# First-layer terms of a graph network taken in row form, with the cube of the step matrix on the other side

## The chip, the cores and the metric

The kernel runs on one core of a Trainium2 chip. Its time is the device time of one execution in microseconds; three timed executions of the kernel before gave 1275.62, 1276.42 and 1278.59 us, a median of 1276.42. The profile is that of one further execution, whose instructions span 1274.9 us.

## What is computed

A residual stack of four graph layers over x (16 batches, 512 nodes, 128 features), with one adjacency matrix (512 x 512). Ahead of each layer stands a layer norm and a ReLU, and its result is added to x. The change concerns layer 0, an ODE layer of eight Euler steps:

```
h = x0 @ fc_in_w.T + fc_in_b
for 8 steps:  f = 0.5 * sigmoid(alpha) * (adj @ h - h) + h @ w_eff - h + x0
              h = h + f / 8
```

Each step is linear: h becomes M h + h V + x0/8, where M acts on the nodes and V on the features. The kernel expands the eight steps into a sum over powers of M, sum over k = 0..8 of M^k (x0 R_k), plus a bias of the same kind, and takes it as three terms by Horner: G0 + M^3 (G1 + M^3 G2), where G_j = sum over q = 0, 1, 2 of (M^q x0) R_(3j+q) + bias. Layer 1 is attention with a mask by the adjacency matrix (scores, softmax over 512 nodes, product with the values), layer 2 a normalised graph convolution with two batch norms, layer 3 two graph convolutions and four short LSTMs.

## The kernel before, in words

Products run in float32r; each operand is held as a high part and a low part, and one product is three matmuls (hi x hi, hi x lo, lo x hi; lines 42 to 44, `split_matmul`). ScalarE makes the high part from PSUM, VectorE the low part (the difference to the high part).

A setup stage (up to 53.4 us) builds M, M^2, M^3 (the tiles m, ah_t, at), the nine matrices R (128 x 128 each), and the bias rows. Then layers 0 and 1 run in nine turns over pairs of batches: turn i has layer 0 of pair i (`zero`) and layer 1 of pair i-1 (`one`), in one order written out by hand for each engine (`turn`, lines 653, 766, 831, 993). So turn 0 has layer 0 alone, turns 1 to 7 both, and turn 8 layer 1 alone, beside preparations of layer 2. Each engine takes its instructions strictly in that order and waits on semaphores. Layer 0 has three PSUM banks in rotation, filled 18 times in a turn: fill f waits until f-3 is drained (`a_slot`, `a_drained`). Layer 1 has four (`c_slot`, `b_drained`).

In a turn, layer 0 transposes x0 (fills 0 and 1), makes M x0 and M^2 x0 for both batches (fills 2 to 5), and has x_t = M^q x0 with the features on the partitions, three powers by two batches by 512 nodes. Then, for j = 2, 1, 0, `g_term` (line 588) makes G_j in the transposed form: R is stationary, x_t moves with 512 columns, three powers by three matmuls for each batch; for j = 1 and 0 the products with M^3 accumulate in the same bank, with the previous term's rows (`g_rows`) stationary and M^3 moving. VectorE adds the bias (`g_full_of`, line 864), TensorE transposes the sum back to rows (`g_transposes`, line 604, eight transposes of 128 x 128), and ScalarE and VectorE split it again (`g_round`, `g_rest`); after j = 0 VectorE adds the rows to X (`residual`, line 879).

Layer 1 in the same turn: transposes, projection, transposes back, then for each batch four score products (`score`), on VectorE edges, mask and maximum (`softmax`, line 912), on ScalarE the exponentials, on TensorE 16 transposes of the probabilities (`probs_transposes`, which waits for all four exponentials, line 635), their split (`round_probs`, `rest_of_probs`), the product with the values (`attend`), VectorE's copy of it (`attention`) and four transposes (`out_transposes`). TensorE's order in a middle turn is: x0 transposes, powers, layer 1's input and projection, G2, transposes, scores of batch 0, G1 with M^3, probabilities of batch 0, transposes of G1, scores of batch 1, attention of batch 0, G0 with M^3, output of batch 0, probabilities of batch 1, transposes of G0, attention and output of batch 1.

GpSimd does the reciprocal square roots of the norms and adds layer 1's bias to X (`add_b`). A DMA queue (SP) loads x and parameters ahead and is not touched.

Of the kernel before, what the change touches and what calls it, by code (L numbers as in the profile page):

```python
# [12 lines left out]
P = 128  # L13
# [22 lines left out]
def as_f32(ap):  # L36
    return ap.bitcast(F32)
# [151 lines left out]
def phase_a(nc, sb, sb_split, sem, passed, bank_a, bank_b, X, ident, pow_half, m_t, scratch, rows_sum, ln2, layer2,  # L189
# [7 lines left out]
    with ctx:  # L197
# [6 lines left out]
        g_full = scratch[:, 8:8 + PAIR, :]  # L204
        rows = scratch[:, 10:12, :].rearrange("p a n -> p (a n)").rearrange("p (k b d) -> p k b d", k=KT, b=PAIR)
        g_bias = scratch[:, 12:12 + SPLIT, :]
        out_t = scratch[:, 15, :]
# [25 lines left out]
        with ExitStack() as tmp:  # L233
# [11 lines left out]
            powers = sb(tmp, "powers", [P, STEPS + 1, 2 * D + 1])  # L245
            r_sum = sb(tmp, "r_sum", [P, STEPS + 1, D])
            r_bias = sb(tmp, "r_bias", [P, STEPS + 1])
            m_rows = sb(tmp, "m_rows", [P, KT, N])
            m_split = sb_split(tmp, "m_split", [P, KT, N])
# [9 lines left out]
            u_filled, link_s, r_hi = sem("u_filled"), sem("setup_link"), sem("r_hi")  # L259
            r_full, w_hi = sem("r_full"), sem("w_l1_hi")  # L260
# [58 lines left out]
            def _(pe):  # L319
# [6 lines left out]
                def v_round(i):  # L326
# [5 lines left out]
                    pe.matmul(bank[:, 2 * D:2 * D + 1], v_i, fcb_col[:, :], start=True, stop=True).then_inc(v_filled, 1)  # L332
# [29 lines left out]
                for f in range(KT, 3 * KT):  # L362
                    m_fill(f)
                    if f == 2 * KT:
# [6 lines left out]
                        last.then_inc(u_filled, 1)  # L371

            @block.vector
            def _(dve):
# [16 lines left out]
                for k in range(KT):  # L391
# [3 lines left out]
                    if k == 0:  # L395
# [4 lines left out]
                        dve.tensor_scalar(wd_t[:, :], bank_b[2][:, 0:D], d_col[:, 0:1], None, ALU.mult).then_inc(v_drained, 1)  # L400
                dve.wait_ge(v_filled, 2)
# [8 lines left out]
                def v_drain(i):  # L410
                    dve.wait_ge(v_filled, i + 3)
                    dve.tensor_copy(powers[:, i, :], bank_b[i % 2][:, 0:2 * D + 1]).then_inc(v_drained, 1)
# [6 lines left out]
                def add_power(i):  # L419
# [4 lines left out]
                    dve.tensor_scalar(r_bias[:, k:k + 1], powers[:, i, 2 * D:2 * D + 1], c, None, ALU.mult)  # L424
# [16 lines left out]
                for f in range(KT, 3 * KT):  # L441
# [17 lines left out]
                    if f == 2 * KT:  # L459
                        dve.wait_ge(u_filled, 1)  # L460
                        for j in range(SPLIT):
                            k = SPLIT * j
                            last = dve.tensor_scalar(g_bias[:, j, :], bank_b[2][:, :], r_bias[:, k + 1:k + 2], r_bias[:, k:k + 1],
                                                     ALU.mult, ALU.add)
                        link(last)
                        for j in range(SPLIT):
                            k = SPLIT * j
# [5 lines left out]
                    if f == 2 * KT + 2:  # L473
                        rest_of_x0(dve, 0)
# [1366 lines left out]
```

## Time and profile before

| what | us |
|---|---|
| three timed runs, median | 1276.42 (1275.62 to 1278.59) |
| span of the profiled execution | 1274.9 |
| setup | 0 to 53.4 |
| first turn (layer 0 of pair 0 alone) | 53.4 to 93.9 |
| a middle turn | 61.1 to 61.4 |
| last turn (layer 1 of pair 7 alone) and end of the stage | 522.3 to 577 |
| layers 2 and 3 | 577 to 1274.9 |

Over the span TensorE is busy 90%, its weight loads 72%, VectorE 70%, ScalarE 45%, GpSimd 12%. In the trace PE is TensorE's matmul queue and PEld its weight loads, DVE is VectorE, ACT ScalarE, POOL GpSimd. A timeline row gives the start, the duration, engine, line of the kernel, operation, output and inputs with their shapes, how many instructions were merged, and in brackets how long the engine had been idle and who released it. Matmuls overlap: the distance of two starts is what one costs. The tile Y is the scratch memory in which scores, probabilities and the sums of G lie.

### The profile page before, as it was taken

Reading aid. Unit: us, or ns where it says so; the run is one execution under the profiler, and the core shown is the slowest. Engines: PE = TensorE matmul, PEld = TensorE weight load, DVE = VectorE, ACT = ScalarE, POOL = GpSimd, SP = SyncE. Lnnn points to the kernel's source line nnn. Section 1 sums busy time; section 2 is a strip of 40 time slices with the busy share of each in tenths; the row PEclk is TensorE's granted clock in tenths of the full one; section 3 lists DMA queues with packets and bytes.
Section 4 is the critical chain, followed back from the end, with each engine's and each line's share of the span. In section 5 each row is a group of like instructions: output and inputs, shape, how many; then the busy total and the mean of one; then the engine's idle time right before and its main releaser. Section 6 shows DMA issues by size and latency. Waiting matters only on the chain. (4 is left out here: it accounts for less than half of the span.)

```text
span 1274.9 us, 17309 instructions
## 1 busy us (share of the span) xinstructions
PE 1141.7 (90%) x5405; PEld 917.2 (72%) x5405; DVE 896.8 (70%) x2156; ACT 574.6 (45%) x1109; POOL 148.1 (12%) x154
## 2 busy tenths in 40 slices
PE   6899999999999999859955698999899989998997
PEld 5777777777777778747843585688568866886686
DVE  6736767677777767698879867657775677566556
ACT  2324353635353534343556535443544454435443
POOL 0001020101102010100024010110111110110011
PEclk9999999999999999888989898999999989999898
DMA  6000000000000000000000300001000100000001
GB/s 174 9 1 1 1 0 0 0 0 0 0 0 0 0 1 0 1 1 1 0 1 1 67 1 1 1 1 34 0 0 0 33 0 0 0 16 17 1 1 34
DMA packets 27543, 12.56 MB, mean 10 GB/s; under 512 B 7152, under 2 KB 26480, under 8 KB 27504
## 3 DMA queue, kind: packets, MB, share of 16 engines
q1 hardware_dynamic: 27504, 12.09, 3.7%
q8 instruction: 19, 0.31, 0.1%
q14 instruction: 20, 0.16, 0.0%
HBM read 7.89 MB, written 4.19 MB: 9 GB/s over the span
## 5 line engine op out<-in xcount | busy, mean ns | idle before, releaser
L1535 ACT ACTIVATE s_gates<-bank_b,gate_bias 128x512 f32<-128x512 f32 (+2 forms) x156 | 75.8, 564 | 55.1 <-PE bank_b L1627 54.8
L1535 ACT ACTIVATE s_gates<-bank_a,gate_bias 128x512 f32<-128x512 f32 (+2 forms) x156 | 75.7, 564 | 53.7 <-PE bank_a L1627 53.6
L165 POOL TENSOR_TENSOR ln_rstd<-ln_var,pow_half 128x8 f32<-128x8 f32 (+1 forms) x24 | 39.4, 1641 | 504.9 <-DVE ln_var L159 504.9
L1724 DVE TENSOR_TENSOR s_c<-s_c,s_gates 128x256 f32<-128x256 f32 (+2 forms) x48 | 42.4, 884 | 77.0 <-ACT s_gates L1535 77.0
L868 DVE TENSOR_TENSOR Y<-bank_a,Y 128x512 f32<-128x512 f32 x48 | 33.0, 688 | 87.9 <-PE bank_a L44 87.9
L1571 POOL TENSOR_TENSOR s_gates<-s_gates 128x256 f32<-128x256 f32 (+2 forms) x48 | 44.9, 935 | 396.4 <-ACT s_gates L1535 396.4
L1740 DVE TENSOR_TENSOR s_h_hi<-s_tc,s_gates 128x512 fp32r<-128x512 f32 (+2 forms) x88 | 50.5, 574 | 51.0 <-ACT s_tc L1538 51.0
L1538 ACT ACTIVATE s_tc<-s_c 128x512 f32<-128x512 f32 (+2 forms) x88 | 45.2, 514 | 86.2 <-DVE s_c L1727 52.0
L741 ACT ACTIVATE Y<-Y,neg_max 128x512 f32<-128x512 f32 x64 | 46.1, 721 | 79.0 <-DVE neg_max L909 76.9
L173 ACT ACTIVATE Y<-X,ln_shift,ln_rstd 128x128 f32 (+1 forms) x128 | 51.0, 482 | 34.9 <-POOL ln_shift L167 34.9
L572 PE MATMUL bank_b<-ident,Y 128*128 128x128 f32 x320 | 46.8, 283 | 15.4 <-DVE Y L929 8.3
L572 PE MATMUL bank_a<-ident,Y 128*128 128x128 f32 x384 | 54.1, 277 | 5.6 <-ACT Y L173 2.5
L42 PE MATMUL bank_a<-x_t_hi,R_hi 128*128 128x512 f32 x144 | 57.1, 397 | 0.0
L44 PE MATMUL bank_a<-x_t_hi,R_lo 128*128 128x512 f32 x144 | 57.0, 396 | 0.0
L43 PE MATMUL bank_a<-x_t_lo,R_hi 128*128 128x512 f32 x144 | 56.9, 395 | 0.0
L44 PE MATMUL bank_b<-s_h_hi,wih_t_lo 128*128 128x256 f32 (+2 forms) x120 | 55.1, 459 | 0.0
L43 PE MATMUL bank_b<-s_h_lo,wih_t_hi 128*128 128x256 f32 (+2 forms) x120 | 55.1, 459 | 0.0
L44 PE MATMUL bank_a<-s_h_hi,wih_t_lo 128*128 128x256 f32 (+2 forms) x120 | 55.0, 458 | 0.0
L43 PE MATMUL bank_a<-s_h_lo,wih_t_hi 128*128 128x256 f32 (+2 forms) x120 | 54.9, 458 | 0.0
L42 PE MATMUL bank_b<-s_h_hi,wih_t_hi 128*128 128x256 f32 (+2 forms) x120 | 54.8, 457 | 0.0
L42 PE MATMUL bank_a<-s_h_hi,wih_t_hi 128*128 128x256 f32 (+2 forms) x120 | 54.6, 455 | 0.0
L572 PEld LDWEIGHTS bank_b<-ident,Y 128*128 128x128 f32 x320 | 38.2, 145 | 21.7 <-DVE Y L929 11.9
(378 smaller groups left out, 3362.7 us busy)
## 6 DMA issues: line engine op xcount, KB each, us to landing
X<-in_x_dram SPq DMA_DIRECT2D x16, 256.0 KB, 4.7
out_dram<-X SPq DMA_DIRECT2D x16, 256.0 KB, 2.6
adj_rows<-in_adj_dram SPq DMA_DIRECT2D x1, 1024.0 KB, 5.9
lstm_raw<-in_L_gnn_Whh_dram SPq DMA_DIRECT2D x1, 768.0 KB, 7.9
w_raw<-in_L_gnn_W_dram SPq DMA_DIRECT2D x2, 128.0 KB, 2.2
wg_raw<-in_L_gnn_Wg_dram SPq DMA_DIRECT2D x2, 64.0 KB, 5.3
bg_raw<-in_L_gnn_bg_dram SPq DMA_DIRECT2D x2, 64.0 KB, 3.6
w_raw<-in_L_gnn_w_dram SPq DMA_DIRECT2D x1, 64.0 KB, 5.2
```

What stands on the lines that cost most here:

```text
L42: pe.matmul(out, w.hi, x.hi, start=start, stop=False, skip_group_check=shared)
L43: pe.matmul(out, w.hi, x.lo, start=False, stop=False, skip_group_check=shared)
L44: return pe.matmul(out, w.lo, x.hi, start=False, stop=stop, skip_group_check=shared)
L165: pool.tensor_tensor(rstd, self.var[:, :], pow_half[:, :], ALU.pow).then_inc(self.has_rstd, 1)
L173: last = act.activation(self.rows[:, k, b, :], self.tile(X, pair, k, b), ACT.Identity, bias=self.of_tile(self.shift, n, t), scale=self.of_ ...
L572: last = pe.transpose(bank[:, k * P:(k + 1) * P], tile, ident[:, :])
L741: act.activation(probs[:, nt, :], scores[:, nt, :], ACT.Exp, bias=neg_max[:, b, nt:nt + 1], scale=-1.0, accum_out=row_sum[:, b, nt:nt + 1] ...
L1535: act.activation(s.gates[:, g, 0:width], s.banks[g][:, 0:width], ACT.Tanh if g == CELL else ACT.Sigmoid, bias=gate_bias[:, p - 1, g:g + 1] ...
L1538: act.activation(s.tc[:, 0:width], s.c[:, 0:width], ACT.Tanh).then_inc(s.has_tc, 1)
L1571: pool.tensor_tensor(s.gates[:, CELL, 0:width], s.gates[:, INPUT, 0:width], s.gates[:, CELL, 0:width], ALU.mult).then_inc(s.added, 1)
L1724: dve.tensor_tensor(c, c, s.gates[:, FORGET, 0:width], ALU.mult).then_inc(s.kept, 1)
L1740: dve.tensor_tensor(hi, tc_w, o_w, ALU.mult).then_inc(s.h_hi, 1)
```

## The change

The operands of G change sides: a 128-node block of x_t is stationary and three matrices of R move at once (R_q, R_(3+q), R_(6+q); 3 x 128 = 384 columns), so that one bank gets G0, G1 and G2 of one block and one batch in rows (`g_terms`; eight fills for four blocks and two batches). VectorE adds the bias, which is now laid out by node block and column, into `g_all`. The products with M^3 have blocks of M^3 stationary and the rows z of both batches moving (256 columns, `cubes`). z takes the memory of x_t for the powers 2 and 1, once the G terms are done. GpSimd adds G0 to X (`first_terms`), VectorE adds the last M^3 product to X (`residual`). No transposes of G remain. On TensorE the first block of G stands where G2 stood; the other three follow the scores of batch 0, the first M^3 stage stands behind the scores of batch 1, the second behind the probabilities of batch 1. On VectorE the bias sums of the last six fills stand one ahead of each step of the softmax of batch 0, the first M^3 sums ahead of steps 4 and 5 of the softmax of batch 1, and the low parts of z behind each softmax. On ScalarE the roundings of z stand behind the exponentials of either batch, and the next pair's normalisation behind the roundings of the probabilities. The setup makes the new bias: a product with the bias repeated over 128 columns in each power round, eight transposes, and eight sums of 384 columns. In the last turn only memory names change.

```diff
+            if f == 2 * KT + 2:
+                pe.wait_ge(has_u_rows, 1)
+                for q in range(2):
+                    for k in range(KT):
+                        last = pe.transpose(bank_b[q][:, k * P:(k + 1) * P], u_rows[:, q, k * P:(k + 1) * P], ident[:, :])
+                last.then_inc(u_filled, 1)
...
+                dve.wait_ge(u_filled, 2)
+                for q in range(2):
+                    last = dve.tensor_copy(u_cols[:, q, :], bank_b[q][:, :].rearrange("p (k n) -> p k n", k=KT)[:, :, 0])
+                link(last)
+                for k in range(KT):
+                    last = dve.scalar_tensor_tensor(terms(g_bias[:, k, :]), thirds(r_bias, 1), u_cols[:, 0, k:k + 1],
+                                                    thirds(r_bias, 0), ALU.mult, ALU.add)
+                link(last)
+                for k in range(KT):
+                    dve.scalar_tensor_tensor(terms(g_bias[:, k, :]), thirds(r_bias, 2), u_cols[:, 1, k:k + 1],
+                                             terms(g_bias[:, k, :]), ALU.mult, ALU.add)
...
-g_rows = sb_split(ctx, "g_rows", [P, PAIR, KT, D])
+z = [x_t[:, 2 - stage, :, :].view("p b n -> p (b n)").view("p (k b e) -> p k b e", k=KT, b=PAIR) for stage in range(2)]
...
+POWERS, CUBES, RESIDUAL = 6, 14, 16
+Z_FULL_AT = (4, 5)
...
-        def g_term(i, j):
...
+        def g_terms(i, blocks):
+            pe.wait_ge(a_drained, A * i + POWERS + A_BANKS)
+            for k in blocks:
+                for b in range(PAIR):
+                    bank = a_slot(i, POWERS + PAIR * k + b)
+                    for q in range(SPLIT):
+                        last = split_matmul(pe, terms(bank[:, 0:SPLIT * D]), x_t[:, q, b, k * P:(k + 1) * P],
+                                            Split(thirds(R.hi, q), thirds(R.lo, q)), q == 0, q == SPLIT - 1)
+                    last.then_inc(a_filled, 1)
+
+        def cubes(i, stage):
+            for h in range(2):
+                bank = a_slot(i, CUBES + 2 * stage + h)
+                if h == 0:
+                    pe.wait_ge(z_lo, 4 * i + 2 * stage + 2)
+                for n in range(2):
+                    m = 2 * h + n
                     for k in range(KT):
-                        last = split_matmul(pe, bank[:, :], g_rows[:, b, k, :], m_t[3][:, k, :], False, k == KT - 1)
+                        last = split_matmul(pe, bank[:, n * PAIR * D:(n + 1) * PAIR * D], m_t[3][:, k, m * P:(m + 1) * P],
+                                            z[stage][:, k, :, :].view("p b e -> p (b e)"), k == 0, k == KT - 1)
                 last.then_inc(a_filled, 1)
-
...
-                g_term(i, 2)
+                g_terms(i, range(0, 1))
             if one:
                 h_transposes(j)
-            if zero:
-                g_transposes(i, 2)
-            if one:
                 score(j, 0)
             if zero:
-                g_term(i, 1)
+                g_terms(i, range(1, KT))
             if one:
                 probs_transposes(j, 0)
-            if zero:
-                g_transposes(i, 1)
-            if one:
                 score(j, 1)
             if final:
                 weight_transposes()
                 dinv_by_column()
+            if zero:
+                cubes(i, 0)
             if one:
                 attend(j, 0)
             if final:
                 adj_transposes(range(SCALED, SCALED + 2))
-            if zero:
-                g_term(i, 0)
             if one:
                 out_transposes(j, 0)
                 probs_transposes(j, 1)
             if final:
                 adj_transposes(range(SCALED + 2, SCALED + KT))
             if zero:
-                g_transposes(i, 0)
+                cubes(i, 1)
...
-        def g_round(i, j):
-            for b in range(PAIR):
-                a_round(i, 8 + 4 * (SPLIT - 1 - j) + b, 0, g_rows.hi[:, b, :, :].rearrange("p k d -> p (k d)"))
+        def z_round(i, stage):
+            for h in range(2):
+                act.wait_ge(a_drained, A * i + (CUBES if stage == 0 else CUBES + h + 1) + A_BANKS)
+                act.activation(z[stage].hi[:, 2 * h:2 * h + 2, :, :], of_pair(g_all, h, 2 - stage), ACT.Copy).then_inc(a_hi, 1)
...
+            if one:
+                exponentials(j, 0)
             if zero:
-                g_round(i, 2)
-            if one:
-                exponentials(j, 0)
+                z_round(i, 0)
+            if one:
+                round_probs(j, 0)
             if ahead:
                 ln0.normalise(act, X, i + 1, i + 1)
                 act.wait_ge(a_filled, A * i + 6)
                 round_x0(act, i + 1)
-            if one:
...
             if final:
                 weights_round()
             if one:
                 exponentials(j, 1)
+            if zero:
+                z_round(i, 1)
...
+        def first_terms(i):
+            pool.wait_ge(a_drained, A * i + CUBES + A_BANKS)
+            xs = X[:, :, bass.ds(PAIR * i, PAIR), :]
+            pool.tensor_tensor(xs, xs, g_all[:, :, :, 0:D], ALU.add).then_inc(has_g0, 1)
...
-        def g_full_of(i, j):
-            for b in range(PAIR):
-                f = 6 + 4 * (SPLIT - 1 - j) + b
+        def g_full_of(i, k, b):
+            f = POWERS + PAIR * k + b
+            if f == POWERS:
+                wait_some(dve, has_g0, i)
+            dve.wait_ge(a_filled, A * i + f + 1)
+            dve.tensor_tensor(g_all[:, k, b, :], banks_0[f % A_BANKS][:, 0:SPLIT * D], g_bias[:, k, :], ALU.add).then_inc(a_drained, 1)
+
+        def z_full(i, h):
+            f = CUBES + h
+            dve.wait_ge(a_filled, A * i + f + 1)
+            of = of_pair(g_all, h, 1)
+            dve.tensor_tensor(of, banks_0[f % A_BANKS][:, :].rearrange("p (k b e) -> p k b e", k=2, b=PAIR), of,
+                              ALU.add).then_inc(a_drained, 1)
+
+        def z_rest(i, stage):
+            for h in range(2):
+                dve.wait_ge(a_hi, A_SPLITS * i + 6 + 2 * stage + h + 1)
+                part = z[stage][:, 2 * h:2 * h + 2, :, :]
+                dve.tensor_tensor(part.lo, of_pair(g_all, h, 2 - stage), as_f32(part.hi), ALU.subtract).then_inc(z_lo, 1)
+
+        def residual(i):
+            dve.wait_ge(has_g0, i + 1)
+            for h in range(2):
+                f = RESIDUAL + h
                 dve.wait_ge(a_filled, A * i + f + 1)
-                dve.tensor_tensor(g_full[:, b, :], banks_0[f % A_BANKS][:, :], g_bias[:, j, :], ALU.add).then_inc(a_drained, 1)
...
+                xs = X[:, 2 * h:2 * h + 2, bass.ds(PAIR * i, PAIR), :]
+                dve.tensor_tensor(xs, banks_0[f % A_BANKS][:, :].rearrange("p (k b e) -> p k b e", k=2, b=PAIR), xs,
...
-        def softmax(j, b):
+        def softmax(j, b, between):
             for step in range(KT + 2):
+                between(step)
...
-                g_full_of(i, 2)
+                for b in range(PAIR):
+                    g_full_of(i, 0, b)
             if one:
                 for b in range(PAIR):
                     c_rest(j, 4 + b, 4 + b, hn_t.hi[:, b, :], hn_t.lo[:, b, :])
-            if zero:
-                g_rest(i, 2)
             if final:
                 adj_rest(range(A_BANKS, KT))
-            if one:
-                softmax(j, 0)
+
+            def more_terms(step):
+                if zero:
+                    g_full_of(i, 1 + step // PAIR, step % PAIR)
+
+            def more_cubes(step):
+                if zero and step in Z_FULL_AT:
+                    z_full(i, Z_FULL_AT.index(step))
+
+            if one:
+                softmax(j, 0, more_terms)
+            else:
+                for step in range(PAIR * (KT - 1)):
+                    more_terms(step)
             if final:
                 degrees()
             if zero:
-                g_full_of(i, 1)
+                z_rest(i, 0)
             if one:
                 rest_of_probs(j, 0)
-            if zero:
-                g_rest(i, 1)
             if final:
                 diagonal()
             if one:
-                softmax(j, 1)
+                softmax(j, 1, more_cubes)
+            else:
+                for step in Z_FULL_AT:
+                    more_cubes(step)
+            if zero:
+                z_rest(i, 1)
             if final:
                 weights_rest()
             if one:
                 scaled(range(0, 2))
             if ahead:
                 rest_of_x0(dve, i + 1)
-            if zero:
-                g_full_of(i, 0)
```

## Rows read from the trace of the kernel before

In a row of the stretches the columns are the stretch, its length, then for PE, PEld, DVE, ACT and POOL the busy time and the number of instructions, then the granted clock, the DMA share and GB/s.

**Rows 1.** TensorE, VectorE, ScalarE, GpSimd busy by stretch: first turn, one middle turn.
```profile
53.40:93.90 40.50, 39.10 (x182) 31.52 (x183) 15.02 (x36) 10.01 (x19) 1.85 (x2) 1.00 0.04 7
...
216.39:277.56 61.17, 58.45 (x293) 47.40 (x293) 44.57 (x131) 27.25 (x59) 8.04 (x8) 1.00 0.00 0
```

**Rows 2.** TensorE in order of time, middle turn: R products, then transposes.
```profile
233.41 0.39 PE L42 MATMUL bank_a<-x_t_hi,R_hi 128*128 128x512 f32 x1
233.64 0.40 PE L43 MATMUL bank_a<-x_t_lo,R_hi 128*128 128x512 f32 x1
...
237.62 0.60 PE L572 MATMUL bank_a<-ident,Y 128*128 128x128 f32 x4
238.06 0.60 PE L572 MATMUL bank_b<-ident,Y 128*128 128x128 f32 x4
```

**Rows 3.** TensorE in order of time, start of the first turn.
```profile
53.49 1.06 PE L572 MATMUL bank_a<-ident,Y 128*128 128x128 f32 x8 [1.85 <-DVEq L1069]
...
70.85 0.63 PE L572 MATMUL bank_a<-ident,Y 128*128 128x128 f32 x4 [0.44 <-DVE Y L868]
```

**Rows 4.** TensorE in order of time, LSTM stage: 256 columns gapped, then contiguous.
```profile
1107.04 0.42 PE L43 MATMUL bank_a<-s_h_lo,wih_t_hi 128*128 128x256 f32 x1
1107.28 0.42 PE L44 MATMUL bank_a<-s_h_hi,wih_t_lo 128*128 128x256 f32 x1
...
1110.16 0.28 PE L1624 MATMUL bank_a<-s_h_hi,whh_t_lo 128*128 128x256 f32 x1
1110.28 0.28 PE L1623 MATMUL bank_a<-s_h_hi,whh_t_hi 128*128 128x256 f32 x1
```

**Rows 5.** VectorE in order of time, middle turn: power rests, then softmax of batch 0.
```profile
232.37 1.28 DVE L861 TENSOR_TENSOR x_t_lo<-bank_a,x_t_hi 128x512 fp32r<-128x512 f32 x2
...
242.82 0.68 DVE L899 TENSOR_TENSOR Y<-bank_a,adj_rows 128x512 f32<-128x512 f32 x1
243.42 0.41 DVE L904 TENSOR_SCALAR Y<-Y 128x512 f32<-128x512 f32 x1
243.75 0.68 DVE L909 CUSTOM_DVE_ANT_0 Y<-Y 128x512 f32<-128x512 f32 x1
...
244.37 0.68 DVE L899 TENSOR_TENSOR Y<-bank_b,adj_rows 128x512 f32<-128x512 f32 x1
```

**Rows 6.** ScalarE in order of time: exponential and its sum, plain roundings.
```profile
254.55 1.11 ACT L717 ACTIVATE g_rows_hi<-bank_a 128x512 fp32r<-128x512 f32 x2
...
549.12 0.71 ACT L741 ACTIVATE Y<-Y,neg_max 128x512 f32<-128x512 f32 x1
549.73 0.19 ACT L741 ACTIVATION_READ_ACCUMULATOR Y<-Y,neg_max 128x1 f32 x1
```

**Rows 7.** TensorE in order of time, last turn: first probability transposes of batch 0.
```profile
549.97 1.33 PE L572 MATMUL bank_b<-ident,Y 128*128 128x128 f32 x5 [7.04 <-ACT Y L741]
```

**Rows 8.** All engines in order of time, LSTM stage: GpSimd beside VectorE.
```profile
808.54 1.28 POOL L1571 TENSOR_TENSOR s_gates<-s_gates 128x512 f32<-128x512 f32 x1 [6.97 <-ACT s_gates L1535]
...
809.08 1.29 DVE L1724 TENSOR_TENSOR s_c<-s_c,s_gates 128x512 f32<-128x512 f32 x1 [3.39 <-ACT s_gates L1535]
```

**Rows 9.** VectorE in order of time, setup.
```profile
27.36 0.42 DVE L412 COPY powers<-bank_b 128x257 f32<-128x257 f32 x1 [0.29 <-PE bank_b L332]
...
50.12 1.22 DVE L229 SCALAR_TENSOR_TENSOR x_lo<-Y,x_hi 128x1024 fp32r<-128x1024 f32 x1
...
52.30 0.69 DVE L416 TENSOR_TENSOR at_lo<-bank_a,at_hi 128x512 fp32r<-128x512 f32 x1 [0.97 <-ACT at_hi L309]
```

**Rows 10.** TensorE in order of time, last turn: two waits.
```profile
568.60 0.47 PE L42 MATMUL bank_b<-probs_t_hi,hn_t_hi 128*128 128x512 f32 x1 [2.04 <-DVE probs_t_lo L892]
...
574.41 1.11 PE L572 MATMUL bank_b<-ident,Y 128*128 128x128 f32 x4 [2.81 <-DVE Y L929]
```

**Rows 11.** Busy time by stretch, columns as in rows 1: after those waits.
```profile
568.00:569.00 1.00, 0.40 (x2) 0.39 (x3) 1.00 (x3) 0.00 (x0) 0.00 (x0) 1.00 0.00 0
...
575.00:576.00 1.00, 0.53 (x3) 0.12 (x1) 0.36 (x2) 0.00 (x0) 0.00 (x0) 0.50 0.00 0
```

More of the change, by code:

```diff
@@ L203, in phase_a, with thirds, terms, of_pair @@
         probs = scratch[:, KT:2 * KT, :]
[L204 to L207, printed above, removed]
+        g_all = scratch[:, 8:14, :].rearrange("p a n -> p (a n)").rearrange("p (k b m) -> p k b m", k=KT, b=PAIR)
+        scaled_rows = scratch[:, 8:10, :]
+        rows = scratch[:, 14:16, :].rearrange("p a n -> p (a n)").rearrange("p (k b d) -> p k b d", k=KT, b=PAIR)
+        spare = sb(ctx, "spare", [P, SPLIT + 1, N])
+        spare_bias = spare[:, 0:SPLIT, :]
+        g_bias = spare_bias.rearrange("p a n -> p (a n)").rearrange("p (k m) -> p k m", k=KT)
+        out_t = spare[:, SPLIT, :]
+        def thirds(part, q):
+            return part[:, q::SPLIT, :]
+        def terms(part):
+            return part.rearrange("p (j e) -> p j e", j=SPLIT)
+        def of_pair(part, h, j):
+            return part[:, 2 * h:2 * h + 2, :, j * D:(j + 1) * D]
         R = sb_split(ctx, "R", [P, STEPS + 1, D])
@@ L460, in _ @@
                         dve.wait_ge(u_filled, 1)
[L461 to L467, printed above, removed]
-                            dve.scalar_tensor_tensor(g_bias[:, j, :], bank_b[3][:, :], r_bias[:, k + 2:k + 3], g_bias[:, j, :],
-                                                     ALU.mult, ALU.add)
+                        for q in range(2):
+                            last = dve.tensor_copy(u_rows[:, q, :], bank_b[q + 2][:, :])
+                        last.then_inc(has_u_rows, 1)
                     if f == 2 * KT + 1:
@@ L586, in m_powers @@
                         last.then_inc(a_filled, 1)
-                def g_term(i, j):
-                    stage = SPLIT - 1 - j
-                    for b in range(PAIR):
-                        f = 6 + 4 * stage + b
-                        bank = a_slot(i, f)
-                        if stage == 0:
-                            pe.wait_ge(a_drained, A * i + 3 + 2 * b + A_BANKS + 1)
-                        for q in range(SPLIT):
-                            last = split_matmul(pe, bank[:, :], R[:, SPLIT * j + q, :], x_t[:, q, b, :],
-                                                q == 0, stage == 0 and q == SPLIT - 1)
-                        if stage:
-                            pe.wait_ge(a_drained, A * i + f - 2 + A_BANKS + 1)
+                def g_terms(i, blocks):
[7 more added lines that the diff above has]
+                            last.then_inc(a_filled, 1)
@@ L602, in g_term @@
                         last.then_inc(a_filled, 1)
-                def g_transposes(i, j):
-                    for b in range(PAIR):
-                        f = 8 + 4 * (SPLIT - 1 - j) + b
-                        bank = a_slot(i, f)
-                        pe.wait_ge(a_drained, A * i + f - 2 + A_BANKS + 1)
-                        transpose_tiles(bank, [g_full[:, b, k * P:(k + 1) * P] for k in range(KT)]).then_inc(a_filled, 1)
                 def in_transposes(j):
@@ L842, in turn @@
                         ln0.scales(pool, pow_half, i + 1)
+                    if not final:
+                        first_terms(i)
                 turn(0, False, False, True)
```

50 lines of the change are left out of this document (20 added, 30 removed).

## The prediction

> **What bounds the kernel now.** I read the busy time by stretch first [rows 1]. The change touches the setup (0 to 53.4 us) and the nine turns of layers 0 and 1 (53.4 to 577); layers 2 and 3 keep their code. In a middle turn TensorE is busy 58.45 of 61.17 us, VectorE 44.57, ScalarE 27.25, GpSimd 8.04, the clock at its full level: TensorE alone sets the period, and only 2.7 us of a turn are waits. Seven such turns (pairs 1 to 7), one first turn without layer 1 (40.5 us), one last turn without layer 0. The chain of waits of the page reaches back only to 728 us, so the argument goes by the order of instructions on each engine. Second, TensorE in order of time: a 512-column product follows the one before after 0.23 us, and four transposes are followed by the next after 0.44, so 0.11 each [rows 2]. Both hold in the whole turn: there is nothing to win but TensorE's own work, and everything to lose by letting it wait.
>
> **What goes.** The 24 transposes of G in a turn: 24 x 0.11 = 2.64 us, on the path in all eight turns that have layer 0. In the first turn also three waits of 0.44 for the sum with its bias ahead of the second batch's transposes [rows 3]: 1.3 us.
>
> **What changes its form at equal cost.** Terms of G: 54 products of 512 columns become 72 of 384; 27,648 columns either way. M^3: 48 of 512 become 96 of 256; 24,576 either way. The question is whether shorter products with a new stationary each keep the rate per column. The LSTM stage has them: 256 contiguous columns, a new stationary each time, 0.12 us apart, about half of 0.23 [rows 4]. So 96 x 0.117 = 11.2 us against 48 x 0.233 = 11.2, and, between those two rows, 72 x 0.175 = 12.6 against 54 x 0.233 = 12.6. The same stage also shows 256 columns taken with gaps (every fourth element): 0.24 apart, twice as long [rows 4]. The moving thirds of R are three whole runs of 128 elements, so they are near to the contiguous row; the other end is priced as a rival.
>
> **What moves: the order on TensorE.** This decides. Before, the 9.8 us of the second term (18 products of R, 24 of M^3) stood between the scores of batch 0 and the transposes of its probabilities and hid the softmax, and 9.8 us more stood behind the first attention product. Now I walk a middle turn. Durations on VectorE, start to start: edges (512 columns) 0.60, mask 0.33, maximum 0.62 [rows 5]; a 384-column bias sum three quarters of 0.60 and a little, 0.47. ScalarE: one exponential 0.71, then 0.19 for its sum, overlapped by 0.1 (0.82); a plain 512-column rounding 0.55 [rows 6]. A result of TensorE is visible 0.2 after its last column (a product shows 0.39 at a pace of 0.23).
>
> (a) The first block of G now waits for all six power rounds. Their last two low parts end on VectorE at 233.65 [rows 5]; the old first product of R began at 233.41 [rows 2]. +0.3.
>
> (b) Zero is the end of the four score products. TensorE fills the six remaining blocks at 1.58, 3.15, ... 9.45. VectorE's softmax has a bias sum *ahead* of each of its six steps, so its first edges wait for the first block (1.78), where before they began during the scores. Step by step: bias sum at 1.78, edges to 2.85; bias sum at 3.35 (second fill), edges, mask to 4.75; at 4.93, with the first maximum, to 6.95; then without a wait to 8.97, 10.39 and, the sixth bias sum and the last maximum, 11.5. The last exponential ends at 12.4. The next thing in TensorE's queue is the transposes of these probabilities, which want all four exponentials: a wait from 9.45 to 12.5. +3.05. (Even if VectorE were abreast of the fills, 0.2 + 0.47 + 0.7 + 0.85 = 2.2 remains, the lower bound.) That TensorE does stand for an uncovered softmax is seen in the last turn, where no G covers it: 7.04 us ahead of these transposes [rows 7].
>
> (c) The 16 transposes end at 14.26. ScalarE does z's two roundings (to 13.5) ahead of the first rounding of probabilities, VectorE the two low parts of z (two SBUF inputs) ahead of theirs. GpSimd's G0 sum starts as the last maximum ends; it is 1024 wide, twice the 1.28 of a 512-wide one [rows 8], so 11.5 to 14.06. In the LSTM stage a VectorE sum with both inputs in SBUF that began 0.54 into GpSimd's instruction took 1.29 and ended 0.55 after it [rows 8], where the maximum, also of two SBUF inputs, takes 0.68 alone [rows 5]. By that row z's low parts end at 14.6 and 15.2 instead of 13.6 and 14.2; then reciprocal and four low parts at 15.9, 16.5, 17.1, 17.7. The first score product of batch 1 needs the first of these for its bank: TensorE waits from 14.26 to 15.95. +1.7; 0.7 if the GpSimd sum disturbs nobody.
>
> The Trainium skill's page "SBUF — State Buffer", section "Who interferes with whom", says that of a GpSimd instruction reading SBUF and a VectorE one with two SBUF inputs the second to issue blocks until the first is through. The trace agrees (1.29 against 0.68); by the rule taken literally the terms above stay as they are, and its other consequence is a rival below.
>
> (d) Scores of batch 1 to 18.75, M^3 of the first stage 48 x 0.117 = 5.6 to 24.4, attention product of batch 0 to 27.2. Then the output's transposes want VectorE's copy of that product. But VectorE's queue has, ahead of the copy, the second half of the M^3 sum (visible 24.6), the last maximum (25.85), and both low parts of the second z, which wait for ScalarE: last exponential 26.75, rounding 27.3; low parts to 28.5, copy to 29.2. +2.1. Before, 9.8 us of G stood here.
>
> (e) Afterwards nothing is late: probabilities of batch 1 are ready since 26.8, the last M^3 stage covers their roundings, and the 0.8 at the turn's end stays.
>
> Middle turn: 0.3 + 3.05 + 1.7 + 2.1 - 2.64 = +4.5; by the lower bounds 0 + 2.2 + 0.7 + 2.0 - 2.64 = +2.3. Seven turns: +31.5 (16 to 32).
>
> First turn, no layer 1 to cover anything: the wait for all powers 0.2 + 0.6 + 0.7 + 0.1 = 1.65; from the last G block to z, with GpSimd's 2.56 in front of the low parts, 0.2 + 0.55 + 2.56 + 0.55 + 0.6 + 0.1 = 4.65 (2.6 without it); between the M^3 stages 0.2 + 0.7 + 0.6 + 0.75 + 0.1 = 2.35; less 2.64 and 1.3: +4.7 (2 to 5).
>
> Setup: the old bias sums were over before VectorE waited 0.97 for the last rounding; the end of the setup is VectorE's, as TensorE then waits 1.85 for its first signal [rows 9, 3]. The new ones sit behind the split of x0 (ends 51.3) and ahead of the last low part (52.3): two small copies 0.2 and eight sums of 384 columns at 0.47 make 55.4, +3.1. Wider power rounds: nine copies of 384 instead of 257 columns (0.42 for 257 [rows 9], so 0.13 more) and nine wider bias columns, 0 to 2.3, mostly beside TensorE's products: I take 0.9. +4.0 (2 to 6). The eight transposes of u (0.9) run beside VectorE.
>
> GpSimd's queue: the G0 sum is last in its turn; the next turn's normalisation comes 20 us later. DMA and layers 2 and 3: nothing.
>
> Sum: 31.5 + 4.7 + 4.0 = +40 on the profiled span of 1274.9: 1315. The timed runs lie 0.7 to 3.7 above that span, median 1276.4, 1.5 above; hence 1316.
>
> **The clock** stands apart. In the last turn a TensorE wait of 2.04 us left it at the full 2.4 GHz, one of 2.81 was followed by 1.2 GHz [rows 10, 11]. The new 3.05 is above that. But the transposes after it at half pace would take 3.5 instead of 1.76, and just this is the room of wait (c): nothing lost. The 2.1 of (d) is nearest to the row that kept the clock: I count 0, and 1.9 (half of the 3.7 us that the clock stayed low over work behind the 7.04 wait) as the other end.
>
> **Rivals.**
> 1. *Faster: the softmax stays hidden.* Then only the transposes go: 8 x 2.64 + 1.3 - 4.0 = -18, 1258. For it: VectorE has 16 us of idle time in a turn, and the old softmax was done 3 us early. Against: its idle time now lies ahead of the first block, not in the softmax. It decides whether the probabilities of batch 0 are ready when the last block is filled; they must come 3 us sooner than I walk. 0.10.
> 2. *Gains and waits cancel* (waits of some 2 us a turn): 1274 to 1279. 0.04.
> 3. *The clock falls at (d) too*: 7 x 1.9 + 2 x 1.9 in the first turn = +17, 1333. 0.15.
> 4. *GpSimd's sum gets in ahead of the last maximum*, by the page's rule on who issues first: the maximum ends 2.5 later, z's low parts are then free (-1.0): +1.5 x 7, 1327. Against: the maximum stands ready behind the bias sum that releases GpSimd. 0.06.
> 5. *The thirds of R go at the pace of the gapped row*: 72 x 0.175 = 12.6 more in eight turns, some 1410. 0.03.
>
> The forecast itself 0.62 (own range 1299 to 1326). The range 1285 to 1336 takes in 3 and 4 and leaves out 1, 2 and 5, 0.17. What this measurement can tell from no change is 0.2%, 2.5 us: slower 0.86, same 0.04, faster 0.10.
>
> **What will show it.** TensorE's idle time by releaser: about 3 us per middle turn ahead of the first probability transposes, on ScalarE's exponential; about 2 us ahead of the output transposes, on VectorE's copy; about 1.7 ahead of the second scores; period about 65.7; TensorE's busy time down by some 20 us. G's products 0.175 apart and M^3's 0.117, or rows 4 misled me. VectorE's first low part of z longer than 0.7 beside GpSimd's sum. I am wrong if the period falls below 61.2: then the order of the queues did not bind as I read it.

## The result, and the profile after

The changed kernel takes 1334.04 us (median of four runs, 1332.61 to 1334.57) against 1276.99 of the kernel before in the same comparison: a ratio of 1.0442, 95% interval 1.0428 to 1.0457. Forecast were 1316 and a range of 1285 to 1336. The profiled execution spans 1331.9 us, its mean granted clock is 0.942 (before: 1274.9 and 0.962).

Busy time by stretch of the changed kernel, first turn and six turns behind it; columns as in [rows 1], to which these rows answer.
```profile
56.66:106.83 50.17, 42.17 (x225) 38.75 (x225) 18.33 (x40) 10.13 (x19) 4.19 (x3) 0.88 0.03 6
106.83:174.42 67.59, 60.20 (x336) 52.85 (x335) 44.52 (x114) 28.22 (x59) 8.97 (x7) 0.95 0.00 1
174.42:242.24 67.82, 59.92 (x335) 52.48 (x335) 47.24 (x135) 28.11 (x59) 10.63 (x9) 0.95 0.00 0
242.24:310.25 68.01, 59.67 (x335) 51.77 (x335) 47.25 (x135) 27.67 (x59) 10.66 (x9) 0.95 0.00 0
310.25:375.97 65.72, 56.92 (x335) 49.72 (x335) 46.93 (x135) 27.57 (x59) 10.62 (x9) 1.00 0.00 0
375.97:443.74 67.77, 60.02 (x336) 52.63 (x335) 47.31 (x135) 28.18 (x59) 10.64 (x9) 0.95 0.00 0
443.74:511.70 67.96, 59.72 (x335) 51.80 (x335) 47.24 (x135) 27.67 (x59) 10.63 (x9) 0.95 0.00 0
```
The six turns do the same work, yet come in two lengths. At clock 1.00 a turn is 65.72 us, the forecast's 65.7; at clock 0.95 it is 67.6 to 68.0. The seventh turn with both layers, 511.70 to 577.25, is 65.55 at 1.00. A middle turn before was 61.17 at clock 1.00.

TensorE of the changed kernel in order of time (start, duration, then the wait ahead and what ended it): the first turn's waits; G and M^3 products; the waits of a turn at clock 0.95; the second scores of the next, also at 0.95; the same places in the turn at clock 1.00.
```profile
56.66 1.94 PE L604 MATMUL bank_a<-ident,Y 128*128 128x128 f32 x8 [4.53 <-DVEq L1122]
72.80 0.44 PE L42 MATMUL bank_a<-R_hi,x_t_hi 128*128 128x384 f32 x1 [1.41 <-DVE x_t_lo L894]
90.11 0.55 PE L42 MATMUL bank_a<-x_t_hi,at_hi 128*128 128x256 f32 x1 [4.32 <-DVE x_t_lo L915]
101.00 0.36 PE L42 MATMUL bank_a<-x_t_hi,at_hi 128*128 128x256 f32 x1 [2.26 <-DVE x_t_lo L915]
...
198.62 0.34 PE L42 MATMUL bank_a<-R_hi,x_t_hi 128*128 128x384 f32 x1
198.80 0.34 PE L43 MATMUL bank_a<-R_lo,x_t_hi 128*128 128x384 f32 x1
211.17 1.09 PE L604 MATMUL bank_b<-ident,Y 128*128 128x128 f32 x8 [2.85 <-ACT Y L767]
214.27 0.79 PE L42 MATMUL bank_b<-h_t_hi 128*128 128x512 f32 x1 [0.35 <-DVE probs_t_lo L932]
217.73 0.28 PE L42 MATMUL bank_a<-x_t_hi,at_hi 128*128 128x256 f32 x1
217.85 0.28 PE L43 MATMUL bank_a<-x_t_lo,at_hi 128*128 128x256 f32 x1
228.33 0.66 PE L604 MATMUL bank_b<-ident,spare 128*128 128x128 f32 x4 [1.95 <-DVE spare L970]
231.70 0.56 PE L42 MATMUL bank_a<-x_t_hi,at_hi 128*128 128x256 f32 x1
...
282.18 0.80 PE L42 MATMUL bank_b<-h_t_hi 128*128 128x512 f32 x1 [0.70 <-DVE probs_t_lo L932]
287.37 0.28 PE L42 MATMUL bank_a<-x_t_hi,at_hi 128*128 128x256 f32 x1
...
347.13 1.09 PE L604 MATMUL bank_b<-ident,Y 128*128 128x128 f32 x8 [2.85 <-ACT Y L767]
350.23 0.50 PE L42 MATMUL bank_b<-h_t_hi 128*128 128x512 f32 x1 [1.14 <-DVE probs_t_lo L932]
353.10 0.28 PE L42 MATMUL bank_a<-x_t_hi,at_hi 128*128 128x256 f32 x1
363.71 0.66 PE L604 MATMUL bank_b<-ident,spare 128*128 128x128 f32 x4 [1.95 <-DVE spare L970]
365.87 0.36 PE L42 MATMUL bank_a<-x_t_hi,at_hi 128*128 128x256 f32 x1
```
Against [rows 2, 4]: products of 384 columns stand 0.18 apart, those of 256 columns 0.12, so the row form nearly keeps the pace per column. The two new waits, 2.85 on the exponential and 1.95 on VectorE's copy, are the same in all seven turns; what differs is behind them. From the copy's wait to the next M^3 product it is 231.70 - 228.33 = 3.37 us in the one turn and 365.87 - 363.71 = 2.16 in the other, for the same 20 transposes. And from the second scores to the M^3 product behind them it is 217.73 - 214.27 = 3.46 in the one, 287.37 - 282.18 = 5.19 in the next and 353.10 - 350.23 = 2.87 in the turn at full clock, for the same 12 products. The clock shows why (stretches of 1 us of the changed kernel; columns as above):
```profile
229.00:230.00 1.00, 1.00 (x8) 1.00 (x7) 1.00 (x4) 0.47 (x1) 0.00 (x0) 0.62 0.00 0
231.00:232.00 1.00, 1.00 (x6) 1.00 (x6) 0.84 (x3) 0.60 (x1) 0.00 (x0) 0.50 0.00 0
...
285.00:286.00 1.00, 1.00 (x4) 0.81 (x3) 0.86 (x2) 0.91 (x2) 0.00 (x0) 0.50 0.00 0
...
364.00:365.00 1.00, 1.00 (x12) 1.00 (x11) 1.00 (x3) 0.16 (x1) 0.00 (x0) 1.00 0.00 0
365.00:366.00 1.00, 1.00 (x12) 1.00 (x11) 1.00 (x6) 1.00 (x3) 0.00 (x0) 1.00 0.00 0
```
0.50 is 1.2 GHz, as in [rows 11]. Behind the wait of 1.95 the clock fell in three of the seven turns (the first, second and fifth; 3.37 to 3.72 instead of 2.16). Behind the wait of 2.85 it fell in five; in the third and the sixth it did so late, and the second scores ran at half pace (5.19 and 5.15 instead of 2.87). In the first, second and fifth it fell early, and the scores lost 0.3 to 0.6.

The difference of the spans, 57.0 us, from the two traces: setup +3.2 (53.49 to 56.66), first turn +10.2 (39.98 to 50.17), the next six turns +37.3 (404.87 against 367.61), the seventh +4.4 (65.55 against 61.18), and +2.0 behind it, in the last turn and layers 2 and 3 (752.64 to 754.65). There the work is the same, and in the kernels below it takes anything from 752.1 to 754.7, so this 2.0 lies within the spread of that stretch.

### The profile page after: what moved, and what is told of

Read it like the earlier page. It is cut to its first block and busy times, and to the rows that moved or that the text cites. A ratio compares the mean times of both kernels' runs of the same rounds, so it can differ in the third digit from the quotient of the medians.

```text
span 1331.9 us, 18076 instructions
## 1 busy us (share of the span) xinstructions
PE 1151.6 (86%) x5749; PEld 955.6 (72%) x5749; DVE 921.4 (69%) x2195; ACT 578.1 (43%) x1109; POOL 168.8 (13%) x162
## 5 line engine op out<-in xcount | busy, mean ns | idle before, releaser
L42 PE MATMUL bank_a<-x_t_hi,at_hi 128*128 128x256 f32 x256 | 74.8, 292 | 6.6 <-DVE x_t_lo L915 6.6
L43 PE MATMUL bank_a<-x_t_lo,at_hi 128*128 128x256 f32 x256 | 73.6, 288 | 0.0
L44 PE MATMUL bank_a<-x_t_hi,at_lo 128*128 128x256 f32 x256 | 73.5, 287 | 0.0
L42 PE MATMUL bank_a<-R_hi,x_t_hi 128*128 128x384 f32 x192 | 65.8, 343 | 2.9 <-DVE x_t_lo L894 2.9
L43 PE MATMUL bank_a<-R_lo,x_t_hi 128*128 128x384 f32 x192 | 65.0, 339 | 0.0
L44 PE MATMUL bank_a<-R_hi,x_t_lo 128*128 128x384 f32 x192 | 64.9, 338 | 0.0
L742 ACT ACTIVATE x_t_hi<-bank_a 128x512 fp32r<-128x512 f32 x48 | 26.3, 596 | 82.6 <-PE bank_a L604 72.2
L902 DVE TENSOR_TENSOR Y<-bank_a,spare 128x384 f32<-128x384 f32 x64 | 35.5, 555 | 37.7 <-PE bank_a L44 37.0
L42 PEld LDWEIGHTS bank_a<-x_t_hi,at_hi 128*128 128x128 f32 x256 | 50.4, 197 | 7.5 <-issue 7.1
```

The lines of the kernel that those rows point to most:

```text
L42: pe.matmul(out, w.hi, x.hi, start=start, stop=False, skip_group_check=shared)
L43: pe.matmul(out, w.hi, x.lo, start=False, stop=False, skip_group_check=shared)
L44: return pe.matmul(out, w.lo, x.hi, start=False, stop=stop, skip_group_check=shared)
```

## The experiments

Theory A: the order of the queues uncovers the softmax and the copy, and only the waits cost. Theory B: the clock that falls behind the waits makes the rest. Theory C: GpSimd's sum of G0 holds VectorE up. Times are medians; the kernel before took 1277.99 beside the first four and 1277.55 beside the last four.

**The copy ahead of z's low parts.**
```
+ attention(j, 0)
  if zero: z_rest(i, 1)
- attention(j, 0)
```


> The changed kernel with one move on VectorE: the copy of batch 0's attention product stands ahead of the second z's two low parts. Theory A (only the order of the queues makes the waits): the copy can begin when the product ends, so the wait of 1.95 us ahead of the output's transposes becomes about 0.8, a middle turn goes from 67.8 to 66.7, the whole to about 1326. Theory B (the wait also takes the clock down, and the work behind it pays): with a wait of 0.8 the clock stays at its full level, the 28 transposes behind it take 2.2 instead of 3.4 and the second M^3 stage 5.75 instead of 6.26, so 1.7 more per turn: a middle turn of 65.0, the whole about 1314. Theory C (GpSimd's sum is what makes VectorE late): no change, since the sum is long over there: 1334.

Measured: 1315.37. TensorE of this kernel in order of time:
```profile
223.90 0.66 PE L604 MATMUL bank_b<-ident,spare 128*128 128x128 f32 x4 [0.79 <-DVE spare L970]
224.39 0.60 PE L604 MATMUL bank_b<-ident,Y 128*128 128x128 f32 x4
```
The wait is 0.79 as worked out, six of the seven turns are 64.4 to 64.6 us at clock 1.00, and one is 65.9 at 0.95. The six turns behind the first gained 16.4 (404.87 to 388.45). A turn at full clock got 1.2 shorter (65.72 to 64.53); six times that, 7.1, is A's share. The other 9.3 is B's: with the second wait shorter, the clock held behind the first one too, in all turns but one. Why it held there, behind the same 2.85, no run settles. C alone doesn't explain the gain. (The transposes behind the copy are 20, not the 28 of the expectation.)

**Bias sums behind the softmax steps.**
```
  for step in range(KT + 2):
-     between(step)
+     if b == 1: between(step)
      ...                                      # edges, mask, maximum
+     if b == 0 and step >= 2: between(step - 2)
+ if b == 0: between(KT); between(KT + 1)
```


> The changed kernel with the bias sums of G moved behind the steps of batch 0's softmax on VectorE (the first behind the third step, the last two behind the last). Theory A: the last exponential ends some 2 us before TensorE fills the last block of G, so the wait of 2.85 ahead of the probability transposes is gone; but z's roundings and low parts still stand ahead of those of the probabilities on ScalarE and VectorE and begin only 0.6 after the last block, so a wait of about 2.4 appears ahead of the second scores: 1.9 gained per turn, 1321. Theory B adds that the clock may fall behind the new wait instead: as little as 0.3 gained per turn, 1332. A theory in which the softmax itself is too long for its cover (no order hides it) says that the wait stays: 1334.

Measured: 1318.07; five of the seven turns are 64.5 to 64.8 at clock 1.00, the sixth is 67.3 and the seventh 66.0. TensorE, GpSimd and VectorE of this kernel in order of time:
```profile
210.30 0.50 PE L42 MATMUL bank_b<-h_t_hi 128*128 128x512 f32 x1 [3.27 <-DVE probs_t_lo L932]
...
206.08 2.36 POOL L860 TENSOR_TENSOR X<-X,Y 128x1024 f32 x1 [19.63 <-DVE Y L902]
206.58 3.01 DVE L915 TENSOR_TENSOR x_t_lo<-Y,x_t_hi 128x512 fp32r<-128x512 f32 x2 [0.70 <-ACT x_t_hi L751]
```
The wait on the exponential is gone, so the softmax was short enough for its cover, and order alone had uncovered it. In its place stands a wait of 3.27 ahead of the second scores, 0.9 more than expected: z's two low parts, ahead of the probabilities' on VectorE, took 3.01 because GpSimd's sum had begun 0.5 before them. The Trainium skill, page "SBUF — State Buffer", section "Who interferes with whom", has it that of a VectorE instruction with two SBUF inputs and a GpSimd one that reads SBUF the second to issue is blocked until the first is through. The trace agrees: GpSimd ends at 208.44, and the first low part, 0.6 ahead of the pair's end, at 208.99. And this wait, longer than any in the changed kernel's middle turns, cost no clock in those five; in the sixth the scores behind it took 5.28 instead of 2.87, in the seventh 4.40. The time is near A's 1321 for another reason than A's: a turn at full clock gained only 1.0 (65.72 to 64.74), not 1.9, and more turns kept their clock (five against two of the changed kernel).

**GpSimd's sum behind z's low parts.**
```
- pool.wait_ge(a_drained, A * i + CUBES + A_BANKS)
+ pool.wait_ge(z_lo, 4 * i + 2)
```


> The changed kernel with GpSimd's sum of G0 put behind the first z's low parts (it waits for them). Theory A and B: the two low parts go from 1.96 to 1.29 us as one row, the wait of 0.35 ahead of the second scores goes, and in the first turn the wait of 4.32 falls by 1.5 to 2: 1328 to 1332 in all, the more if the first turn's M^3 products then keep their clock. Theory C (the sum beside VectorE is what makes the kernel slower): 1.7 per turn and 2.6 in the first, 1319.

Measured: 1322.29, between the theories. VectorE and GpSimd of the changed kernel in order of time, then VectorE and busy time by stretch of this one:
```profile
209.50 0.68 DVE L949 CUSTOM_DVE_ANT_0 Y<-Y 128x512 f32<-128x512 f32 x1
209.78 2.62 POOL L860 TENSOR_TENSOR X<-X,Y 128x1024 f32 x1 [20.28 <-DVE Y L902]
211.59 1.96 DVE L915 TENSOR_TENSOR x_t_lo<-Y,x_t_hi 128x512 fp32r<-128x512 f32 x2 [1.40 <-ACT x_t_hi L751]
```
```profile
210.40 1.29 DVE L915 TENSOR_TENSOR x_t_lo<-Y,x_t_hi 128x512 fp32r<-128x512 f32 x2 [1.40 <-ACT x_t_hi L751]
```
```profile
173.16:238.15 64.99, 56.90 (x335) 49.73 (x335) 46.26 (x135) 27.55 (x59) 10.43 (x9) 1.00 0.00 0
...
304.25:371.81 67.56, 59.91 (x336) 53.04 (x335) 46.96 (x135) 28.23 (x59) 10.41 (x9) 0.95 0.00 0
```
The low parts took 1.29 against 1.96 in the changed kernel. Between turns at full clock this is worth 65.72 - 64.99 = 0.73, and in the first turn the wait of 4.32 became 2.73: some 6.7 us in all. Of the other 5 of the 11.75, some 2 lie in the six turns, where two, and a third in part, kept their clock here and one in the changed kernel; another 2 lie in the last turn and layers 2 and 3, which the edit doesn't touch. So C is a real but small term.

**Idle products in the waits, too many.**
```
+ pe.wait_ge(o_drained, PAIR * j + 1); keep_warm(pe, bank_out, ident, 20)   # ahead of probs_transposes(j, 0)
+ keep_warm(pe, bank_out, ident, 12)                                        # ahead of out_transposes(j, 0)
+ keep_warm(pe, bank_out, ident, 30)                                        # first turn, ahead of cubes(0, 0)
```


> The changed kernel with idle products of 128 columns, of no use to the result, on TensorE ahead of three waits: 20 ahead of the probability transposes of batch 0, 12 ahead of the output's transposes, 30 ahead of the first turn's M^3. They fill the waits and don't lengthen them (about 2.2 of 2.85, 1.3 of 1.95, 3.3 of 4.32). Theory A: nothing changes but TensorE's busy time: 1334. Theory B: the clock stays at its full level; the 28 transposes and the M^3 stage behind the output's wait gain 1.7 per turn, those of the probabilities 1.3, which comes back as a wait of 1.3 to 1.7 ahead of the second scores, and the first turn's first M^3 stage takes 5.8 instead of 8.6: about 1319.

Measured: 1328.89. The premise on their length failed: one idle product took 0.22, not 0.11 (30 of them from 86.05 to 92.67, in the trace as 60 matmul records), so they lengthened every wait they were to fill. Even so the kernel got faster, with clock 1.00 and 66.4 to 66.6 us in every turn behind the first. That speaks against A alone; the next kernel separates the two.

**Idle products that fit** (11 ahead of the probability transposes, 7 ahead of the output's, and 17 and 9 ahead of the first turn's two M^3 stages).

> The changed kernel with idle products on TensorE once more, few enough to stay inside the waits: in the run with more of them one took 0.22 us, so 11 ahead of the probability transposes (2.4 of 2.85), 7 ahead of the output's (1.5 of 1.95), 17 and 9 ahead of the first turn's two M^3 stages (3.7 of 4.32, 2.0 of 2.26). Theory B (the clock that falls behind the waits is the part of the slowdown that the walk left out): all seven turns take 65.7 as the one undisturbed turn of the changed kernel does, and the first M^3 stage 5.8 instead of 8.6: about 1334 - 5 x 2.1 - 3 = 1320. Theory A (waits alone): 1334.

Measured: 1318.83. Busy time by stretch of this kernel, two middle turns:
```profile
235.60:301.33 65.73, 60.96 (x371) 54.02 (x371) 46.93 (x135) 27.57 (x59) 10.65 (x9) 1.00 0.00 0
301.33:367.08 65.75, 60.98 (x371) 54.03 (x371) 46.92 (x135) 27.56 (x59) 10.65 (x9) 1.00 0.00 0
```
The waited-for work comes no earlier (the probability transposes begin 12.54 behind the first product of G's second block, against 12.55 in the changed kernel), and all turns behind the first take 65.6 to 65.8, the length of the one undisturbed turn; the first takes 46.6 instead of 50.2. Of the 15.2 us gained, 10.7 lie in the six turns behind the first and 3.6 in the first: this is B.

**Bias sums out of the setup.**
```
- eight scalar_tensor_tensor of 384 columns at the end of the setup
+ the same eight in turn 0, four behind power_rest(0, 1), four behind power_rest(0, 2)
```


> The changed kernel with the eight bias sums of 384 columns moved out of the end of the setup into the first turn, behind two of the power splits, where VectorE has idle time. If these sums are what makes the setup late: the first transposes begin at about 53.8 instead of 56.7, the wait ahead of them is 1.7 instead of 4.53, so the clock stays up and the twelve products behind them take 2.8 instead of 4.6: 5 us off, about 1329. If the wider power rounds are what costs: no more than 1 us off, 1333.

Measured: 1325.37. TensorE of this kernel in order of time:
```profile
54.59 1.07 PE L597 MATMUL bank_a<-ident,Y 128*128 128x128 f32 x8 [1.92 <-DVEq L1127]
```
The wait of 4.53 became 1.92, and the first turn lost the half-speed start: 54.59 + 48.42 = 103.0 at its end, against 106.8. These 3.8 us are the edit's own; expected were 5. The start at 54.59 is still 1.1 behind the 53.49 of [rows 3]. The wider power rounds stand in front of it; but in the seven traces with the changed kernel's setup the start lies anywhere from 56.66 to 57.94, so that one trace doesn't resolve 1.1. Of the further 4.9 of the measured 8.7, 2.9 lie in the seven turns, whose code is untouched: three kept their clock here, two in the changed kernel. The other 2.0 lie in the last turn and layers 2 and 3.

**All orders mended.** The two reorderings of VectorE above, and
```
  ACT:  + round_probs(j, 0) ahead of z_round(i, 0)
  DVE:  + rest_of_probs(j, 0) ahead of z_rest(i, 0)
  PE:   + probs_transposes(j, 1) ahead of out_transposes(j, 0)
```


> The changed kernel with the queues' order mended in layers 0 and 1, and nothing else: on VectorE the bias sums of G behind the softmax steps, the probabilities' low parts ahead of the first z's, the copy ahead of the second z's low parts; on ScalarE the probabilities' roundings ahead of the first z's; on TensorE the second batch's probability transposes ahead of the output's transposes. The arithmetic is the changed kernel's own. Theories A and B (order, and the clock that the waits take): no wait over 1 us is left between the scores of batch 0 and the last M^3 stage, the clock is 1.00 in all middle turns, a middle turn is 65.72 - 2.85 - 1.95 - 1.0 + 0.3, about 60.2, under the 61.17 of the kernel before; the setup and the first turn stay as in the changed kernel (some 13 us late): about 1283 in all. Rival (the row form itself is what costs, its softmax and its z cannot both be hidden): a new wait ahead of the second scores or of the M^3 products of 1.5 to 2 us, middle turns of 62, 1296 or more.

Measured: 1279.86, ratio to before 1.0020 (1.0011 to 1.0029). Busy time by stretch, and TensorE in order of time, of this kernel:
```profile
226.64:286.33 59.69, 56.75 (x335) 49.80 (x335) 46.12 (x135) 27.67 (x59) 10.40 (x9) 1.00 0.00 0
```
```profile
260.30 0.34 PE L44 MATMUL bank_a<-R_hi,x_t_lo 128*128 128x384 f32 x1
260.47 1.04 PE L604 MATMUL bank_b<-ident,Y 128*128 128x128 f32 x8
...
262.49 0.50 PE L42 MATMUL bank_b<-h_t_hi 128*128 128x512 f32 x1
```
The last block of G is followed at once by the probability transposes, and these by the second scores. A turn is 59.69, 1.5 under the 61.17 of [rows 1]: the rival of this run falls, and the row form by itself is the better one in a middle turn. (The new order took no wait away that the kernel before still has: its waits in that turn, 0.71, 0.98 and 0.78, stand in the reordered kernel too, as 0.71, 0.98 and 0.79.) Of the 54 us that the mending is worth, 7 x 6.0 = 42 are the waits (65.72 to 59.69), and most of the rest is the clock (10.5 in the changed kernel's first six turns with both layers).

**Setup and first turn mended too**: the reordered kernel with the moved bias sums, GpSimd's first sum behind z's low parts, and 5, 11 and 9 idle products in the first turn's waits.

> The reordered kernel, with the setup and the first turn mended too: the eight bias sums of 384 columns go from the end of the setup into the first turn, GpSimd's first sum waits for z's low parts, and idle products of 128 columns (5, 11 and 9 of some 0.22 us) stand ahead of G and of the two M^3 stages of the first turn. Theories A and B: the first transposes begin at about 54 instead of 56.7, their clock stays, the first turn takes about 43 instead of 50: some 9 us off the reordered kernel, about 1274, which ties with the kernel before or beats it by a little. If the reordered kernel's middle turns are 62 or more, this one stays over 1285.

Measured: 1270.92, ratio to before 0.9954 (0.9940 to 0.9967): faster than both kernels. Busy time by stretch of this kernel, first turn and a middle turn:
```profile
54.96:98.06 43.10, 42.27 (x275) 39.83 (x276) 20.69 (x48) 10.04 (x19) 4.23 (x3) 1.00 0.04 8
217.03:276.55 59.52, 56.42 (x335) 49.70 (x335) 46.09 (x135) 27.65 (x59) 10.41 (x9) 1.00 0.00 0
```
Setup and first turn end at 98.06, 4.6 later than before (93.47); seven turns of some 1.7 less give back 12.1, and the stretch behind them is 0.6 longer. That makes the -6.9 between the profiled spans; the medians differ by 6.6.

## Why the forecast came out as it did

**The direction held, and so did the mechanism of the waits.** The transposes were worth little, the order of the queues decided, and the waits stand where the walk put them.

- (a) Expected 0.3; the wait is 0.21, and 0.36 with the delay of the product behind it.
- (b) Expected 3.05 on the exponential; 2.85.
- (c) Expected 1.7 ahead of the second scores; 1.14 in the turn at full clock, and 0.70 to nothing in the five turns where the clock fell during the transposes. There the half clock of the transposes is free, as the paragraph on the clock has it. GpSimd's part was put at 1.0; mending it gave 0.73. The fourth rival, the sum ahead of the last maximum, did not occur: the maximum began 0.2 to 0.3 ahead of the sum in all turns and took its usual 0.68.
- (d) Expected 2.1 on the copy; 1.95.
- Equal cost of the forms: G 72 x 0.177 = 12.7 against 12.6, M^3 about 11.6 (5.75 and 5.84 for 48 each in the turn at full clock) against 11.2. So 0.5 a turn was lost that the forecast counted as nothing.

With the 2.64 of the transposes off, these terms add up to 4.2; a turn at full clock is 4.55 longer than before, forecast were 4.5. So 65.72 against 65.7 is in part luck: the misses of the terms nearly cancel, and some 0.4 is assigned to none of them.

The fifth rival, the pace of the gapped row, fell with G's 0.18. The gapped row of [rows 4] stands in a stretch at half clock, which the forecast did not see. The reading holds all the same: at full clock the kernel before shows such products 0.23 apart, against 0.12 for contiguous ones. TensorE of the kernel before in order of time, then busy time by stretch, for this place and for that of [rows 4]:
```profile
1101.43 0.41 PE L1623 MATMUL bank_a<-s_h_hi,wih_t_hi 128*128 128x256 f32 x1
1101.66 0.41 PE L1624 MATMUL bank_a<-s_h_hi,wih_t_lo 128*128 128x256 f32 x1
```
```profile
1100.00:1102.00 2.00, 2.00 (x13) 1.91 (x12) 0.29 (x2) 1.52 (x4) 0.46 (x1) 1.00 0.00 0
1107.00:1108.00 1.00, 1.00 (x6) 1.00 (x5) 0.94 (x3) 0.83 (x3) 0.00 (x0) 0.50 0.00 0
```

**The step that failed is the clock's, counted 0.** Five of the first six turns lost 1.9 to 2.3 us each to it (65.72 against 67.6 to 68.0), 10.5 in all. It failed in two places.

- At (d) it leaned on the nearest row, a wait of 2.04 that kept the clock [rows 10, 11]. In three turns the wait of 1.95 lost it: the transposes behind it took 1.2 to 1.6 more (3.37 to 3.72 against 2.16) and the M^3 products 0.1 to 0.4, some 1.65 together. That is the third rival, whose price of 1.9 was near for such a turn; but it was given for all turns.
- At (b) it argued that half pace is free, as it only fills the room of (c). So it is while the transposes alone are slow: 211.17 to 214.27 and 347.13 to 350.23 are both 3.10. But the scores behind them paid too: 0.3 to 0.6 in the three turns where the clock fell early, and 2.3 in the two where it fell late (5.19 instead of 2.87). No rival named that.

So the measured 1334 lies beyond the forecast's own 1299 to 1326, in the part of the range kept for the third rival. That rival's 1333 lies beside it, but only part of the loss is by its mechanism. Nor did one wait's length decide, as the forecast had it: between turns of one kernel it is the same. What the clock costs is shown by the idle products that fit; why it falls in one turn and not in the next stays open.

**The first turn** was forecast at +4.7 and is +10.2. Its waits are near to what was worked out (1.41, 4.32 and 2.26 against 1.65, 4.65 and 2.35; the first two sums of the forecast in fact come to 1.60 and 4.56). The missing 5 is clock again: the transposes and twelve products behind the setup's wait of 4.53 take 6.17 us where they took 3.70, and the M^3 stage behind the wait of 4.32 takes 8.5 where 5.8 is its length. Both waits were in the sum, their clock was not; the third rival had 3.8 for the first turn.

**The setup** was forecast at +4.0 and is +3.2 in this trace. In the six experiments that keep this setup it is +3.2 to +4.5 (starts at 56.71 to 57.94), so 4.0 is borne out.

**TensorE's busy time** was to fall by some 20 us; it rose from 1141.7 to 1151.6, as work at half clock counts as busy. In the turn at full clock it fell by 1.5 (58.45 to 56.92), so about 12 was all there was to see.

**The first rival** (the softmax stays hidden) failed as foreseen: VectorE's idle time lay ahead of the first block. Mending the order shows what it would have been worth, 59.7 a turn.

## What to carry to other kernels

When work is rearranged on an engine that sets the period, list what each removed stretch covered before pricing what replaces it: here 2.64 us of transposes were traded for the cover of the softmax and of a copy, and reordering three queues got both. Price a new wait twice, by its length and by the work behind it at half clock, and keep the second price in the range even where the nearest row kept its clock. If turns of the same work differ in length, compare the granted clock by turn first: the turn at full clock tells what the order costs, the others what the clock costs.

## What the runs showed of the hardware that was not expected

- The clock behind a wait is not settled by its length. In the turns with one of 3.15 to 3.28 (bias sums behind the softmax) it was kept in five of seven; behind one of 1.95 it was lost in three of the changed kernel's seven. The sum of it repeats, as the changed kernel's four times lie within 2.0 us. What decides from turn to turn of one kernel, no run here settles.
- Idle products that fit into the waits, with no other edit, made the kernel 15.2 us faster (1334.04 to 1318.83).
- One idle product of 128 columns took 0.22 us and stands in the trace as two matmul records, where a transpose of the same size takes 0.11 and is one.
- GpSimd's sum of 1024 columns delayed a pair of low parts by 0.67 us where it began 1.8 ahead of them, and by 1.7 where it began 0.5 ahead.
